# A four-layer graph network on one core: the power of the norms in layer 2 by ScalarE and a Newton step, and the last bias added by VectorE

**Profiler page.** One profiled execution on the slowest core, in us unless ns is written; L12 is line 12 of the kernel. 1 busy time (PEld: TensorE's weight loads), 2 busy tenths in 40 slices (PEclk: granted clock), 3 DMA queues, 4 the chain that ended last, 5 costly groups with the idle time before them and its releaser, 6 DMA issues. The chain is left out here.

```text
span 4744.7 us, 54017 instructions
## 1 busy us (share of the span) xinstructions
PE 3663.4 (77%) x15798; PEld 2484.5 (52%) x15798; DVE 3648.6 (77%) x9444; ACT 1801.7 (38%) x3682; POOL 3458.8 (73%) x3540
## 2 busy tenths in 40 slices
PE   5888999996888888857777736766766666649997
PEld 4666777764555555535444424444444444436664
DVE  5999989996999999952111139999999999847775
ACT  1222333322444444432222225566566566412222
POOL 2444677747888888848888778888888888557776
PEclk9899999998999999979888867777777777779999
DMA  3555666653444444435555523333333333135553
GB/s 133 198 206 211 221 225 231 238 207 114 146 149 151 146 149 145 148 107 102 102 103 101 93 69 97 93 103 104 93 102 107 94 101 110 58 120 174 168 173 121
DMA packets 335987, 653.76 MB, mean 138 GB/s; under 512 B 61243, under 2 KB 241257, under 8 KB 323150
## 3 DMA queue, kind: packets, MB, share of 16 engines
q1 hardware_dynamic: 211086, 429.70, 26.6%
q0 software_dynamic: 122304, 220.50, 18.2%
q10 hardware_dynamic: 2304, 0.11, 0.0%
HBM read 351.95 MB, written 309.21 MB: 139 GB/s over the span
## 5 line engine op out<-in xcount | busy, mean ns | idle before, releaser
L870 PE MATMUL ps_sum<-msg,same 128*128 128x264 f32 x1960 | 646.0, 490 | 292.5 <-DVE msg L838 244.2
L870 PEld LDWEIGHTS ps_sum<-msg,same 128*128 128x128 f32 x1960 | 454.9, 242 | 473.3 <-DVE msg L838 274.4
L1223 DVE COPY adds_add<-ps_add_add 128x1024 f32<-128x1024 f32 x49 | 60.0, 1224 | 505.5 <-PE ps_add_add L1250 505.5
L429 PEld LDWEIGHTS ps_dots_d<-vec_cols,turns_d 128*128 128x128 f32 x3136 | 388.4, 197 | 113.8 <-issue 60.0
L452 PE MATMUL ps_rank_d<-pick,coefT_d 128*128 128x512 f32 x784 | 422.8, 625 | 1.8 <-DVE x_d L468 1.1
L566 POOL DMA_INDIRECT node_slot<-slot_s,one_idx x196 | 192.9, 984 | 298.3 <-DMA node_slot<-slot_s,one_idx 151.6
L1240 PE MATMUL ps_sum_add<-equal_add,mrow_add 128*128 128x256 f32 (+3 forms) x784 | 282.4, 524 | 160.9 <-ACT mrow_add L1174 160.9
L429 PE MATMUL ps_dots_d<-vec_cols,turns_d 128*128 128x64 f32 x3136 | 391.1, 280 | 7.2 <-ACT turns_d L420 6.6
L420 ACT ACTIVATE turns_d<-ps_turn_d 128x512 f32<-128x512 f32 x392 | 231.4, 594 | 426.5 <-PE ps_turn_d L410 420.3
L1405 ACT ACTIVATE y_g<-y_g,rs_g 128x256 f32<-128x256 f32 x392 | 202.6, 587 | 436.4 <-POOL rs_g L1322 436.4
L1139 POOL DMA_INDIRECT mid_rows<-adds_add,aidx_add x196 | 310.0, 1582 | 71.9 <-issue 58.9
(11 more groups left out here) (240 smaller groups left out, 9356.1 us busy)
## 6 DMA issues: line engine op xcount, KB each, us to landing
x_d<-x_dram SPq DMA_DIRECT2D x49, 2048.0 KB
out_dram<-x_d SPq DMA_DIRECT2D x49, 2048.0 KB, 7.3
ends<-dst_rows_dram SPq DMA_DIRECT2D x98, 256.0 KB, 3.6
run_rows<-kept_g SPq DMA_DIRECT2D x49, 512.0 KB, 3.3
mid_rows<-kept_g SPq DMA_DIRECT2D x49, 512.0 KB, 4.6
mid_rows<-own_g SPq DMA_DIRECT2D x49, 512.0 KB, 6.1
end_rows<-lifted_g SPq DMA_DIRECT2D x49, 512.0 KB, 3.1
end_rows<-y_g SPq DMA_DIRECT2D x49, 512.0 KB, 3.5
```

The costliest lines, as they stand in the source:

```text
L429: t = self.nc.tensor.matmul(self.ps_dots[k % 2][:, 3 * j:3 * j + DOTS], self.turns[q % 2][:, c, u * P:(u + 1) * P], self.m["vec_cols"][:, ...
L870: t = self.nc.tensor.matmul(self.ps_sum[j % 2][:, 0:H * HW], self.same[r % 2][:, tri(u, j):tri(u, j + 1)], self.msg[:, u, :, :].rearrange( ...
```

**Starting point.**

| what | us |
|---|---|
| median of three runs | 4737.03 |
| the profiled execution, its span | 4746.5, 4744.7 |
| layer 2, 3300 to 3700 us: busy PE, DVE, ACT, POOL | 280.1, 386.0, 244.6, 333.2 of 400 |
| last stage, 4230 to 4650 us: busy PE, DVE, ACT, POOL | 420.0, 314.5, 95.5, 318.8 of 420 |
| granted TensorE clock in these two stretches | 0.75, 1.00 |
| ScalarE's wait for GpSimd's scales, layer 2, 3000 to 4100 us | 351.7 in 40 waits |
| the products with the row of ones, last stage | 109.8 in 196 instructions |

**Computes.**

```python
def _layernorm(x, axis=-1, eps=1e-05):
    m = jnp.mean(x, axis=axis, keepdims=True)
    v = jnp.var(x, axis=axis, keepdims=True)
    return (x - m) / jnp.sqrt(v + eps)
...
def _L2_gnn_ref(x, edge_index, lin_w, att, ln_w, ln_b):
    ...
    alpha = ex / (denom[dst] + SOFTMAX_EPS)
    msg = xp[src] * alpha[:, :, None]
    out = jax.ops.segment_sum(msg, dst, num_segments=N)
    ...
    out = (out - mu) * jax.lax.rsqrt(var + LN_EPS) * ln_w + ln_b
    out = jax.nn.elu(out)
    return out + x
...
def _L3_gnn_ref(features, edge_src, edge_dst, edge_weight, W, b):
    msgs = features[edge_src] * edge_weight[:, None]
    agg = jax.ops.segment_sum(msgs, edge_dst, num_segments=N_NODES, indices_are_sorted=True)
    return jnp.einsum('ni,oi->no', agg, W) + b
...
x = _layernorm(x + _L2_gnn_ref(x, edge_index, L2_gnn_lin_w, ...), axis=-1)
x = _layernorm(x + _L3_gnn_ref(x, src, dst, edge_weight, L3_gnn_W, L3_gnn_b), axis=-1)
```

**Change tried.** In layer 2 the power of GpSimd, `(var + eps) ** -0.5`, is replaced: ScalarE takes the logarithm and the exponential of -0.5 times it, and GpSimd makes one Newton step of four small operations on the result. In the last stage the products with the row of ones are gone, each output tile starts its own accumulation, and VectorE adds `b3`, spread over the partitions, in an operation of its own after the sum of `ps_out` and `own`.

```diff
@@ -1272,14 +1272,16 @@
         st = [sb(f"st{i}", [P, 6 * U, 6]) for i in range(2)]
         rs = [sb(f"rs{i}", [P, 2, 6 * U]) for i in range(2)]
         wk, half = sb("wk", [P, 6, 6 * U]), sb("half", [P, 6 * U])
+        root = sb("root", [P, 2, 6 * U])
         queue = m["gather_sems"].all[12:28]
         got_s, got_d, written = queue[0:NS], queue[NS:NS + NE], queue[NS + NE:NS + NE + NZ]
         kept_out, lifted_out = [sem(f"kept_out{i}") for i in range(NY)], [sem(f"lifted_out{i}") for i in range(NL)]
         marked, stats, scalars, rows_s_ready, rows_d_ready, y_normed, affine, exps_y, sums_y = (
             sem(n) for n in ("marked", "stats", "scalars", "rows_s_ready", "rows_d_ready", "y_normed", "affine",
                              "exps_y", "sums_y"))
-        kept_ready, lifted_done, lifted_ready, z_added, z_ready, vec, pool_n = (
-            sem(n) for n in ("kept_ready", "lifted_done", "lifted_ready", "z_added", "z_ready", "vec", "pool_n"))
+        kept_ready, lifted_done, lifted_ready, z_added, z_ready, vars_ready, logs, roots, vec, pool_n = (
+            sem(n) for n in ("kept_ready", "lifted_done", "lifted_ready", "z_added", "z_ready", "vars_ready", "logs", "roots", "vec",
+                             "pool_n"))
         col = dict(s=0, d=U, o=2 * U, u=3 * U, l=4 * U, z=5 * U)
 
         with nc.Block() as block:
@@ -1316,7 +1318,22 @@
                         pool.wait_ge(lifted_ready, r)
                     elif r >= -1:
                         pool.wait_ge(rows_d_ready, r + 2)
-                    norm_chain(nc, c, st[(r - 1) % 2], wk, half, 6 * U, rs[r % 2], vec)
+                    s, w, t = st[(r - 1) % 2], wk, rs[r % 2]
+                    c.do(nc.gpsimd.tensor_tensor(w[:, 0, :], s[:, :, 1], s[:, :, 4], ALU.subtract))
+                    c.do(nc.gpsimd.tensor_tensor(w[:, 1, :], s[:, :, 2], s[:, :, 5], ALU.add))
+                    c.then(nc.gpsimd.tensor_tensor(w[:, 2, :], s[:, :, 1], s[:, :, 4], ALU.add))
+                    c.do(nc.gpsimd.tensor_tensor(w[:, 3, :], w[:, 0, :], half[:, :], ALU.mult))
+                    c.then(nc.gpsimd.tensor_scalar(w[:, 4, :], w[:, 1, :], 1.0 / F, LN_EPS, ALU.mult, ALU.add))
+                    c.then(nc.gpsimd.tensor_tensor(w[:, 3, :], w[:, 3, :], w[:, 3, :], ALU.mult))
+                    nc.gpsimd.tensor_tensor(w[:, 4, :], w[:, 4, :], w[:, 3, :], ALU.add).then_inc(vars_ready, 1)
+                    c.do(nc.gpsimd.tensor_scalar(w[:, 5, :], w[:, 2, :], -0.5, None, ALU.mult))
+                    pool.wait_ge(vars_ready, r + 4)
+                    pool.wait_ge(roots, r + 4)
+                    c.then(nc.gpsimd.tensor_tensor(w[:, 0, :], root[:, 1, :], root[:, 1, :], ALU.mult))
+                    c.then(nc.gpsimd.tensor_tensor(w[:, 0, :], w[:, 0, :], w[:, 4, :], ALU.mult))
+                    c.then(nc.gpsimd.tensor_scalar(w[:, 0, :], w[:, 0, :], -0.5, 1.5, ALU.mult, ALU.add))
+                    c.then(nc.gpsimd.tensor_tensor(t[:, 0, :], w[:, 0, :], root[:, 1, :], ALU.mult))
+                    nc.gpsimd.tensor_tensor(t[:, 1, :], w[:, 5, :], t[:, 0, :], ALU.mult).then_inc(vec, 1)
                     pool.wait_ge(vec, r + 4)
                     twice = rs[r % 2][:, :, U:2 * U]
                     nc.gpsimd.tensor_scalar(twice, twice, 2.0, None, ALU.mult).then_inc(scalars, 1)
@@ -1410,6 +1427,10 @@
                     if 0 <= r + 2 < G:
                         for i in range(4):
                             core.act_copy(act, r + 2, i // 2, i % 2)
+                    act.wait_ge(vars_ready, r + 4)
+                    nc.scalar.activation(root[:, 0, :], wk[:, 4, :], ACT.Ln).then_inc(logs, 1)
+                    act.wait_ge(logs, r + 4)
+                    nc.scalar.activation(root[:, 1, :], root[:, 0, :], ACT.Exp, scale=-0.5).then_inc(roots, 1)
                     act.wait_ge(scalars, r + 4)
                     if 0 <= r - 1 < G:
                         norm(r, y[(r - 1) % NY], "o").then_inc(y_normed, 1)
@@ -1545,7 +1566,6 @@
         carry = sb("carry", [P, KC])
         before = sb("before", [P, G], I32)
         beforef = sb("beforef", [P, G])
-        b3_1 = sb("b3_1", [1, F])
         st = [sb(f"st{i}", [P, U, 6]) for i in range(2)]
         rs = [sb(f"rs{i}", [P, 2, U]) for i in range(2)]
         wk = [sb(f"wk{i}", [P, 8, U]) for i in range(2)]
@@ -1590,7 +1610,6 @@
             @block.sync
             def _(sp):
                 sp.dma_start(before[:, :], m["dst_before"].partition_broadcast(P)).then_inc(const_in, 16)
-                sp.dma_start(b3_1[:, :], m["b3"]).then_inc(const_in, 16)
                 for r in range(G):
                     if r >= 2:
                         sp.wait_ge(same_ready, r - 1)
@@ -1625,7 +1644,7 @@
             def _(v):
                 c = Steps(v, vec)
                 c.do(nc.vector.memset(carry[:, :], 0.0))
-                v.wait_ge(const_in, 32)
+                v.wait_ge(const_in, 16)
                 c.then(nc.vector.tensor_copy(beforef[:, :], before[:, :]))
 
                 def equals(r):
@@ -1660,6 +1679,7 @@
                     nc.vector.tensor_tensor(z[r % NZ][:, :, :], ps_out[r % 2][:, :, :], own[r % NO][:, :, :], ALU.add
                                             ).then_inc(z_made, 1)
                     v.wait_ge(z_made, r + 1)
+                    c.then(nc.vector.tensor_tensor(z[r % NZ][:, :, :], z[r % NZ][:, :, :], row_of(m["b3_b"][:, :], U), ALU.add))
                     for u in range(U):
                         t = nc.vector.bn_stats(st[r % 2][:, u, :], z[r % NZ][:, u, :])
                     c.then(t)
@@ -1718,15 +1738,12 @@
                     if r >= 2:
                         pe.wait_ge(z_made, r - 1)
                     for h in range(2):
-                        nc.tensor.matmul(ps_out[r % 2][:, 2 * h:2 * h + 2, :], m["ones_1"][:, :],
-                                         b3_1[:, :].unsqueeze(1).to_broadcast([1, 2, F]), start=True, stop=False)
                         for u in (2 * h, 2 * h + 1):
                             for k in range(KC):
                                 t = nc.tensor.matmul(ps_out[r % 2][:, u, :], aggT[r % 2][:, k, u * P:(u + 1) * P], w3t[:, k, :],
-                                                     start=False, stop=(k == KC - 1 and u % 2 == 1))
+                                                     start=(k == 0), stop=(k == KC - 1))
                     t.then_inc(prod_done, 1)
 
-                pe.wait_ge(const_in, 32)
                 sums(0)
                 for r in range(G):
                     if r + 1 < G:
```

**Estimate beforehand.** The prediction took GpSimd to set the rounds of layer 2 and to fill the last stage too. It summed 4737 - 83 (layer 2) + 10 (last stage) to about 4664 us, between 4612 and 4722.

**Effect.** Change in run time: -1.5%.

The changed kernel takes 4666.29 us (median of 4 runs, 4661.53 to 4669.33) against 4739.26 us for the kernel before in the same comparison: a ratio of 0.9848, with a 95% interval of 0.9831 to 0.9865. The profiled execution has a span of 4659.7 us.

The account below looks back on a forecast made before the run.

Parts of the forecast that it names:

- GpSimd fills and sets the round of layer 2: Attention layer 2: GpSimd's gathers, scatters, issue gaps, power and addition fill the 27.3 us round; it waits for no other engine.
- VectorE's long one-row product is held by GpSimd's addition: Layer 2: the carry's product takes 2.91 us, of which 2.5 us are not work, held until GpSimd's addition ends.
- GpSimd falls to 24.6 us a round: Layer 2: the 4.2 us power leaves GpSimd, four small steps of 0.3 us come; its round falls to about 24.6 us.
- Layer 2 gains 1.7 us a round, 83 us: Layer 2: a round of 25.6 us, some of VectorE's stall remaining; 1.7 us less over 49 rounds, 83 us.
- The last stage gains at most 8 us from TensorE's products: Last stage: 2.2 us of products go, but GpSimd's transfers fill it; at most 0.2 us a round, 8 us in all.
- VectorE's addition stretches the transfers: Last stage: the new 1.2 us addition costs a third of a layer 2 gather's stretch (1.0 to 1.8 us); about 10 us net.
- The way to the other side: Layer 2 gains nothing, each last-stage round loses 0.6 us to the stretched gather; near 4767 us; chance of slower 0.05.

**Why the time fell by 73 us, and which steps of the prediction held.**

The main cause is the power that left GpSimd in attention layer 2. GpSimd set the round there, and the round went from 27.4 to 26.1 us. Layer 2 as a whole, its beginning and end included, became 73.5 us shorter, and the medians differ by 73.0 us. With the change in layer 2 alone the ratio was 0.9842, beside 0.9848 for the whole change. With 2.9 us of useless work put back on GpSimd, behind the point at which the scales leave, the kernel took 4751.52 us beside 4753.08 us of the kernel before: the gain was gone, though the scales came as early. With VectorE relieved instead, by leaving the carry between rounds out of the kernel before, the time stayed at 4754.6 us.

- **GpSimd fills and sets the round of layer 2: right for the kernel before.** The run with the useless work and the one without the carry show it from both sides. That ScalarE waited 8.8 us a round for the scales (351.7 us in 40 waits) and that VectorE was busy for 96% of the time looked like two other limits; neither was one.
- **VectorE's long one-row product is held by GpSimd's addition: right.** It took 2.91 us before and 0.49 us after, when the addition ran at another moment, and the stall went to the operation that the addition meets now: a small copy, 0.45 us before and 1.39 us after. In the steady rounds the product ended 0.3 us behind the addition's end, and the copy ends less than 0.1 us behind it. The Trainium skill, in SBUF — State Buffer, section "Who interferes with whom", says that GpSimd shares a pair of ports with VectorE under an exclusive lock, that a VectorE operation with two inputs in this memory contends with a GpSimd instruction that reads it, and that copies can contend too. Of VectorE's modes that use two ports it says that whoever issues first holds the shared pair for the whole instruction. The trace agrees on the wait until the end: the product and the copy both end within 0.3 us of the addition's end. It doesn't settle who comes first: the copy's record begins 1.0 us behind the addition's, but the product's began 0.1 to 0.3 us ahead of it, and the product was held all the same.
- **GpSimd falls to 24.6 us a round: wrong, it is 26.1 us.** This is the step that failed. GpSimd's operations from the statistics to the scales (the norm) shrank by more than the 2.7 us forecast: 7.66 us from first to last operation in one round before, 4.41 us after, 3.25 us less. But the prediction priced the twelve gathers and scatters as they were. As the round shifted, the scatters came to lie beside VectorE's operations with two inputs: in one round two of four take 1.82 and 1.99 us in place of 1.0, and the mean goes from 0.999 to 1.427 us. Four of them cost 1.71 us a round, over half of what the norm saved.
- **Layer 2 gains 1.7 us a round, 83 us: close, too high.** It gained 1.3 us a round in the steady part and 73.5 us in all. The prediction took 25.6 us a round, a microsecond above GpSimd's 24.6 us, for the stall of VectorE that would come back; 0.9 us did, on the copy. By the sums, though, it was GpSimd with its stretched scatters that held the round: it waits for no engine in the steady rounds but 0.18 us for ScalarE. VectorE, busy for 965 of 1000 us, is as good as full too, and no run relieved it in the changed kernel, so this is argued and not shown.
- **The last stage gains at most 8 us from TensorE's products: half right.** With the products left out, and VectorE's addition too, the part in which gathers are still issued shrank from 480.0 to 474.5 us, by 5.5 us, since GpSimd's eight transfers fill it as well. Missing from the prediction was the end: behind the last gather TensorE works off what has piled up (TensorE is busy for 36.1 us of it before, for 13.6 us in this run), and that part fell from 63.5 to 53.1 us, 10.4 us more. Together 15.9 us.
- **VectorE's addition stretches the transfers: right in kind.** It was charged with a third of the 0.8 us by which one gather of layer 2 is stretched beside two such additions, 13 us over 49 rounds; with it the stage is 16.4 us longer than without (544.0 and 527.6 us). The prediction's own two terms, 8 us back and 13 us lost, make 5 us lost, not the 10 us that it wrote; measured, the stage went from 543.5 to 544.0 us, since the part behind the last gather, which the prediction left out, fell from 63.5 to 55.1 us.
- **The way to the other side, an addition that meets VectorE in every round and takes the whole gain: not here, but it exists.** In the changed kernel the addition did hold the copy in every steady round, for 0.9 us, and most of the gain stayed. With one scatter less a round in layer 2, a comparison of VectorE that met the addition was held for 2.8 us in 13 rounds in a row, and the round stood at 27.5 us although GpSimd had less to do.

That the total came out 2 us from the forecast is luck, as the errors cancel: layer 2 gave 9.5 us less than forecast, and the last stage lost 9.5 us less.

**What to carry to other kernels.**

Here the engine that waited for no other, gaps of issue included, set the pace, though another showed a higher share of busy time: part of that share was an operation held by the first one. Give the work back at a place where nothing waits for it, and see whether the time returns; that parts work from latency in one run, though not work from the contention that comes with it. The price of a transfer or a small operation depended on what ran beside it on the other engine, so a change of the schedule reprices all of them: here over half of the saved work came back in that way.

**What the runs showed of the hardware that was not expected.**

A scatter issued by GpSimd beside a VectorE operation with two inputs takes up to 2.0 us in place of 1.0, by where it starts: in one round after the change, the two that began 0.29 and 0.08 us behind the start of such an operation took 1.82 and 1.99 us, while in a round of the kernel before one that began 0.04 us ahead took 1.02 us.

The two engines fall into a fixed pattern. In the changed kernel nearly every round is 26.1 us to a tenth; with one scatter less a round, one and the same execution had 13 rounds at 27.5 us and later ones at 24.8 to 26.3 us, with VectorE's comparison of 384 columns at 3.2 us in the first and at 0.41 us in the others.
